# Expert units' rows of a decoder layer turned by transposing DMA transfers instead of by TensorE

### What is the reference?

```python
logits = jnp.einsum('bsd,ed->bse', tgt, Wr) + br
top_v, top_i = jax.lax.top_k(logits, 2)
top_w = jax.nn.softmax(top_v, axis=-1)
router_w = jnp.sum(jax.nn.one_hot(top_i, 8) * top_w[..., None], axis=-2)
h = jax.nn.relu(jnp.einsum('bsd,efd->bsef', tgt, W1) + b1)   # W1: 8 x 512 x 128
o = jnp.einsum('bsef,edf->bsed', h, W2) + b2                 # W2: 8 x 128 x 512
tgt2 = jnp.einsum('bsed,bse->bsd', o, router_w)
y = _layer_norm(tgt + tgt2, gamma, beta)
x = _layernorm(x + y)
```

### Which lines change?

SP now issues two transposing DMA transfers for each unit, one for each 128 rows, straight from the unit's buffer to `xuT`, which has four buffers instead of two. The two new ones lie in `x1T`, the two old ones where they were. PE's transposes, the PSUM banks for them and DVE's copies are gone, and so are their semaphores. On SP a unit's transposes stand behind the load of the unit two further on, and they wait for the load of their own unit and for the up multiplication four units back. PE waits for a unit's two transfers before its up multiplication.

```diff
--- before.py
+++ after.py
@@ -39,6 +39,7 @@
     RW = D + 16
     PR = 8
     XD, OD, KD = 5, 6, 8
+    XT = 4
     FIRST_FINAL = EARLY_UNITS + 5
     FINAL_STEP = 3
     PADS = 4 * TB + 1
@@ -376,7 +377,9 @@
         halves = floats.bitcast(F16)
         ou = [floats[:, first + 2 * D * n:first + 2 * D * (n + 1)].rearrange("p (s d) -> p s d", s=2)
               for first in (0, 1280) for n in range(OD // 2)]
-        xuT = [halves[:, 1536 + 2 * U * n:1536 + 2 * U * (n + 1)].rearrange("p (a t) -> p a t", a=2) for n in range(2)]
+        xuT_more = x1T[:].rearrange("p a b -> p (a b)").bitcast(F16).rearrange("p (n a t) -> p n a t", n=2, a=2)
+        xuT = [xuT_more[:, n] for n in range(XT - 2)] + [
+            halves[:, 1536 + 2 * U * n:1536 + 2 * U * (n + 1)].rearrange("p (a t) -> p a t", a=2) for n in range(2)]
         h_hi, h_lo = ([halves[:, 4096 + FC * U * n:4096 + FC * U * (n + 1)].rearrange("p (c t) -> p c t", c=FC)
                        for n in part] for part in ((0, 1), (2, 3)))
         rows2 = W2_raw[:].rearrange("p a b -> p (a b)")
@@ -418,8 +421,7 @@
         tab_ready = ctx.enter_context(nc.semaphore("tab_ready"))
         unit_in = [ctx.enter_context(nc.semaphore(f"unit_in{n}")) for n in range(XD)]
         ids_ready = ctx.enter_context(nc.semaphore("ids_ready"))
-        t_psum = ctx.enter_context(nc.semaphore("t_psum"))
-        xuT_ready = ctx.enter_context(nc.semaphore("xuT_ready"))
+        xuT_in = [ctx.enter_context(nc.semaphore(f"xuT_in{n}")) for n in range(XT)]
         h_psum = ctx.enter_context(nc.semaphore("h_psum"))
         h_hi_ready = ctx.enter_context(nc.semaphore("h_hi_ready"))
         h_lo_ready = ctx.enter_context(nc.semaphore("h_lo_ready"))
@@ -515,9 +517,9 @@
 
             return 0 <= u - 3 < T - 1
 
-        def turned_bank(j):
-
-            return 4 + j if j < 2 else 7
+        def turned_over(eng, j):
+
+            eng.wait_ge(xuT_in[j % XT], 32 * (j // XT + 1))
 
         def sent_by(eng, j):
 
@@ -589,10 +591,24 @@
             def load_unit(j):
 
                 if j >= XD:
-                    sp.wait_ge(t_psum, j - XD + 1)
+                    turned_over(sp, j - XD)
                     sp.wait_ge(ids_ready, j - XD + 1)
                 row = sp.value_load(unit_tab[0:1, 0, j:j + 1], min_val=0, max_val=UNUSED)
                 sp.dma_start(xu[j % XD], xs[bass.ds(row, U), :].rearrange("(s p) r -> p s r", p=P)).then_inc(unit_in[j % XD], 16)
+
+            def turn_over(j):
+
+                sp.wait_ge(unit_in[j % XD], 16 * (j // XD + 1))
+                if j == 0:
+                    after(sp, qkv_copied, B)
+                if j == 2:
+                    after(sp, pv_psum, B - 1)
+                if j >= XT:
+                    sp.wait_ge(h_psum, 2 * (j - XT + 1))
+                rows = xu[j % XD].bitcast(F16)
+                for s in range(2):
+                    sp.dma_start_transpose(xuT[j % XT][:, :, s * P:(s + 1) * P], rows[:, s, 0:2 * D]
+                                           ).then_inc(xuT_in[j % XT], 16)
 
             def load_rows(t):
 
@@ -614,16 +630,24 @@
             sp.wait_ge(tab_ready, 1)
             for j in range(NUS[0]):
                 load_unit(j)
+                if j >= 2:
+                    turn_over(j - 2)
+            for j in range(NUS[0] - 2, NUS[0]):
+                turn_over(j)
             for t in range(T - 2, T):
                 posted_by(sp, t)
             sp.wait_ge(tab_ready, 2)
             for j in range(NUS[0], NU):
                 load_unit(j)
+                if j >= NUS[0] + 2:
+                    turn_over(j - 2)
                 if j == FIRST_FINAL + 4:
                     for n in range(EARLY_UNITS - OD, EARLY_UNITS):
                         sent_by(sp, n)
                 if 0 <= j - FIRST_FINAL - 4 < EARLY:
                     load_rows(j - FIRST_FINAL - 4)
+            for j in range(NU - 2, NU):
+                turn_over(j)
             for t in range(EARLY - 1):
                 store_tile(t)
             for n in range(NU - OD, NU):
@@ -1250,29 +1274,11 @@
             project(T - 1)
             cross_turns(b_slot, 1, 2, TB * (T + 1) + 1)
 
-            def turn_over(j):
-
-                pe.wait_ge(unit_in[j % XD], 16 * (j // XD + 1))
-                if j == 0:
-                    after(pe, qmT_ready, B)
-                elif j == 1:
-                    after(pe, kT_ready, B)
-                elif j == 2:
-                    after(pe, att_ready, B)
-                else:
-                    pe.wait_ge(xuT_ready, j)
-                rows = xu[j % XD].bitcast(F16)
-                turned = PS[:, turned_bank(j), 0:U].bitcast(F16).rearrange("p (a s t) -> p a s t", a=2, s=2)
-                for part in range(2):
-                    for s in range(2):
-                        last = pe.transpose(turned[:, part, s, :], rows[:, s, part * D:(part + 1) * D], identh[:])
-                last.then_inc(t_psum, 1)
-
             def up(j, e):
 
-                pe.wait_ge(xuT_ready, j + 1)
+                turned_over(pe, j)
                 need(pe, h_lo_ready, 2 * (j - 1))
-                x_hi, x_lo = xuT[j % 2][:, 0, :], xuT[j % 2][:, 1, :]
+                x_hi, x_lo = xuT[j % XT][:, 0, :], xuT[j % XT][:, 1, :]
                 for c in range(FC):
                     h = PS[:, 2 * (j % 2) + c // 2, (c % 2) * U:(c % 2 + 1) * U]
                     w_hi = W1_hi[:].rearrange("p (e c) f -> p e c f", e=E)[:, bass.ds(e, 1), c, :]
@@ -1311,20 +1317,18 @@
                     pe.wait_ge(rank_read, T)
                     count(T)
 
-            pe.wait_ge(tab_ready, 1)
-            turn_over(0)
-            turn_over(1)
             for j in range(1, TB):
                 one_slot(b_slot, T + 1, j)
+            pe.wait_ge(tab_ready, 1)
             after(pe, p_ready, 2 * B)
+            after(pe, qmT_ready, B)
+            after(pe, kT_ready, B)
             owner_of = {}
             for j in range(NU):
                 if j == NUS[0]:
                     pe.wait_ge(tab_ready, 2)
                 owner_of[j] = pe.value_load(unit_tab[0:1, 1, j:j + 1], min_val=0, max_val=E - 1)
                 up(j, owner_of[j])
-                if j + 2 < NU:
-                    turn_over(j + 2)
                 if 3 <= j < 7:
                     route_last(j - 3)
                 if j > 0:
@@ -2252,13 +2256,6 @@
                 dve.tensor_tensor(ids[:, j % KD, :], xu[j % XD][:, :, D].bitcast(I32), unused_ids[:, j, :], ALU.min
                                   ).then_inc(ids_ready, 1)
 
-            def turn_copy(j):
-
-                dve.wait_ge(t_psum, j + 1)
-                need(dve, h_psum, 2 * (j - 1))
-                dve.tensor_copy(xuT[j % 2].rearrange("p a t -> p (a t)"), PS[:, turned_bank(j), 0:U].bitcast(F16)
-                                ).then_inc(xuT_ready, 1)
-
             def h_low(j, q):
 
                 dve.wait_ge(h_hi_ready, 2 * j + q + 1)
@@ -2304,7 +2301,6 @@
 
             for j in range(2):
                 keep_ids(j)
-                turn_copy(j)
             for j in range(1, TB):
                 one_slot(b_slot, T + 1, j)
             for j in range(NU):
@@ -2312,7 +2308,6 @@
                     h_low(j, q)
                 if j + 2 < NU:
                     keep_ids(j + 2)
-                    turn_copy(j + 2)
                 if j == 0:
                     second_stats(T + 1)
                 if j == 1:
```

### What did one profiled run look like?

How to read it: one execution, slowest core, us unless ns; L and a number is a source line. 1 busy time by engine, 2 the same in 40 slices (tenths; PEclk the granted TensorE clock), 3 DMA queues, 4 the chain that set the end, 5 groups by cost and what they waited for, 6 DMA issues and landing times.

```text
span 773.9 us, 19343 instructions
## 1 busy us (share of the span) xinstructions
PE 616.5 (80%) x6294; PEld 532.2 (69%) x6308; DVE 564.0 (73%) x1708; ACT 471.6 (61%) x966; POOL 480.7 (62%) x655
## 2 busy tenths in 40 slices
PE   2678998999897679999999989986876888977600
PEld 0367887788896568888888878875764777766500
DVE  4988999999955775878878787865545554478765
ACT  4665888888745567777676767744241444445524
POOL 6267777778863555546777776835356555567653
PEclk9799999999999599999999999989888999999955
DMA  6511221212234334333110100002121322342141
GB/s 185 184 15 21 24 23 24 24 24 22 37 80 149 136 124 166 157 137 133 38 31 17 34 18 21 17 24 63 51 67 57 88 64 74 114 131 65 42 129 54
DMA packets 113106, 55.39 MB, mean 72 GB/s; under 512 B 70624, under 2 KB 103840, under 8 KB 113024
## 3 DMA queue, kind: packets, MB, share of 16 engines
q1 hardware_dynamic: 103984, 25.46, 14.6%
q10 hardware_dynamic: 4496, 19.02, 6.3%
q0 software_dynamic: 4544, 9.84, 3.7%
HBM read 21.25 MB, written 33.05 MB: 70 GB/s over the span
## 4 chain that ended last, share of the span: by engine, by line
PE 52%; DVE 17%; issue 12%; ACT 9%; another core or an unknown queue 4%; DMA 2%; POOL 2%; SPq 1%; ACTq 0%; DVEq 0%; POOLq 0%
PE PS L1191 14%; PE PS L988 10%; PE PS L1099 5%; PE PS L1109 4%; DVE PS L1890 3%; DVE W_raw L2265 2%; PE PS L1158 2%; PE PS L1280 2%; PE PS L1282 1%; DMA W_raw<-in_L_ffn_W_dram 1%; PE PS L1297 1%; DVE bn L1843 1%; PE PS L1281 1%; PE PS L1157 1%
## 5 line engine op out<-in xcount | busy, mean ns | idle before, releaser
L988 PE MATMUL PS<-prod,ident 128*128 128x144 f32 x1024 | 137.9, 295 | 8.8 <-DVE hctx L1870 8.5
L988 PEld LDWEIGHTS PS<-prod,ident 128*128 128x128 f32 x1024 | 132.2, 196 | 16.6 <-issue 9.4
L1191 PE MATMUL PS<-W_raw 128*72 128x128 f32 x1024 | 131.1, 283 | 10.4 <-issue 5.9
L759 POOL TENSOR_TENSOR prod<-prod,v 128x2048 f32<-128x2048 f32 x32 | 117.5, 3673 | 32.6 <-ACT prod L1394 32.6
L1191 PEld LDWEIGHTS PS<-W_raw 128*72 128x72 f32 x1024 | 117.2, 148 | 15.7 <-issue 10.3
L879 POOL DMA_INDIRECT ys<-W_raw,ids x78 | 78.5, 1006 | 67.6 <-ACT W_raw L1626 37.7
L2153 DVE TENSOR_REDUCE m<-PS 128x8 f32<-128x1024 f32 x64 | 78.0, 1218 | 44.4 <-PE PS L1109 44.2
L2265 DVE SCALAR_TENSOR_TENSOR W_raw<-PS,W_raw 128x512 f16<-128x512 f32 x78 | 50.7, 685 | 61.8 <-ACT W_raw L1616 46.2
L819 POOL DMA_INDIRECT xs<-Y,spot_u x64 | 64.3, 1005 | 26.8 <-issue 15.0
L1890 DVE TENSOR_REDUCE PS<-pair_sq 128x128 f32<-128x1024 f32 x64 | 75.0, 1218 | 0.0
L1550 ACT ACTIVATE W_raw<-PS 128x1024 f32<-128x1024 f32 x64 | 65.8, 1028 | 14.7 <-remote 11.5
(11 more groups left out here) (320 smaller groups left out, 1551.7 us busy)
## 6 DMA issues: line engine op xcount, KB each, us to landing
xs<-pad ACTq DMA_DIRECT2D x16, 1152.0 KB, 4.6
Y<-xs SPq DMA_DIRECT2D x39, 144.0 KB
W_raw<-ys SPq DMA_DIRECT2D x16, 256.0 KB
W_raw<-in_L_ffn_W_dram SPq DMA_DIRECT2D x1, 2048.0 KB
shuffle<-hctx SPq DMA_DIRECT2D x32, 64.0 KB, 3.0
Y<-shuffle SPq DMA_DIRECT2D x32, 64.0 KB, 1.7
cs<-in_ctx_dram SPq DMA_DIRECT2D x8, 256.0 KB
out_dram<-W_raw SPq DMA_DIRECT2D x8, 256.0 KB, 2.3
```

The source lines that it names most:

```text
L759: pool.tensor_tensor(rows[:, :, 0:D].rearrange("p t (d h) -> p t d h", d=HD), a.broadcast_to((P, H, HD, H)), v.broadcast_to((P, H, HD, H)) ...
L988: last = pe.matmul(PS[:, 6, 0:TC], ident[:], prod2[:, i % 2, TC * t:TC * (t + 1)], start=(t == 0), stop=(t == H - 1))
L1191: last = pe.matmul(PS[0:HO, 7, a * P:(a + 1) * P], v_frame[:, i % 2, a, HO * n:HO * (n + 1)], PT[:, i % 2, 8 * a + n, :], start=(n == 0), ...
```

### What were the times without the change?

| what | value |
| --- | --- |
| time before, median of 3 runs | 775.19 us (768.91 to 775.49) |
| the profiled execution: its own time | 775.59 us |
| the profiled execution: its span | 773.9 us |
| mean granted TensorE clock | 0.921 |
| busy PE, DVE, ACT, POOL | 616.5, 564.0, 471.6, 480.7 us |
| chain that ended last, by engine | PE 52%, DVE 17%, issue 12%, ACT 9% |
| mean DMA traffic | 72 GB/s |

### Faster or slower?

Change in run time: +0.79%.

| kernel | median (range) | runs | ratio to before (95% interval) |
| --- | --- | --- | --- |
| before | 775.15 us (768.91 to 777.63) | 16 | |
| after | 781.12 us (774.50 to 784.08) | 16 | 1.0079 (1.0052 to 1.0106) |

The change makes the kernel slower by 0.8%, 6 us; the interval leaves out 1. The profiled execution after has a span of 777.3 us, against 773.9 us before.

A forecast was written before the change was run, and what follows sets the result against it. The prediction took PE to bound most of the unit loop; it counted PE's busy transposes, 0.41 us x 39 = 16 us, as gained and nothing of its idle time, and forecast 760 us, with a range of 740 to 815.

The forecast's parts named there:

- 16 us of PE's work: Unit loop, PE: the transposes' busy time, 0.41 us a unit x 39 units, counted as gained.
- a transfer that holds up the DMA engines: Unit loop, DMA queue: at 3.5 us a transfer, 7 us a unit, kernel 865 us; slower by over 1% had chance 0.34.
- An outcome within 1%: Whole kernel: a time within 1% of the kernel before, chance 0.12.
- PE is the engine nearest to full: Unit loop, 630 to 675 us: PE busy 40.57 of 45 us, DVE, ACT and POOL about half.
- the idle part: PE's 11.3 us idle before its transposes in 140 us; might move to the low part's waits, nothing counted as gained.
- the busy part: PE's transposes in the unit loop: 12.2 us busy in 140 us, 0.41 us a unit, counted as gained.
- DVE gets back only 0.425 us a unit: Last ten units: DVE sets the pace there and gets back only 0.425 us a unit.
- Two 64 KB transfers take about 3 us a unit of the DMA engines: Unit loop, DMA engines: two added transfers estimated at about 3 us of a unit's 4.7 us, which fits.
- The share of 0.28: Unit loop, DMA engines: taken as a load's share, beside which the two added transfers had to fit.
- The danger is a transfer of over 2.4 us: Unit loop, DMA queue: two such transfers outlast a unit; slower by over 1% had chance 0.34.
- Near the first units nothing is lost: Start of the unit loop: no loss, as PE still has attention work then.
- With four buffers the transfers run some 14 us ahead: Unit loop: transfers run about three units, 14 us, ahead, which hides their latency.

### Why was the prediction wrong?

The prediction was 760 us, 2% faster, by taking 16 us of PE's work out of a loop that it took to be bound by PE. The kernel became 0.8% slower, 781.12 against 775.15 us. **The main cause is SP's time to issue transposing transfers.** Each holds SP for 1.21 us in the trace, where a plain transfer holds it for 0.40 us; two a unit leave SP no time to spare in a loop of about 4 us a unit: it waits only 17 us between 550 and 730 us, where it waited 121 us in the kernel before. With the transfers left out the kernel took 771.27 us (before: 774.95 us); with table reads on SP in their place, 2.3 us a unit for the transfers' 2.5 us, and none of their data moved, 782.74 us. With one transfer a unit instead of two, it took 768.86 us (before: 773.58 us).

Two terms of the sum failed, and together they make about the 21 us between 760 and 781 us: of the 16 us of gain only 3.7 us were there to be had, and a cost of 9.5 us was not in the sum at all. The time lies within the stated range of 740 to 815 us, but the path that the prediction gave to a slower kernel, a transfer that holds up the DMA engines, isn't the one that was taken; that the range holds the time is luck. An outcome within 1% had the smallest chance, 0.12.

Point by point:

- *PE is the engine nearest to full, busy 40.57 of 45 us, so its work sets the pace.* This step failed. With the transposes put back on PE alone, into a bank that nobody reads, the kernel took 767.29 us, no more than without them. In the profiled executions its loop, from the first unit's up multiplication to the last one's, was as long as without them, 168.0 and 168.3 us. The busy time misled in two ways. A matmul's row on the timeline lasts 0.22 to 0.28 us, but the next one starts long before it ends. These are PE's first rows of an up and of a down multiplication in the kernel after:

```profile
649.66 0.28 PE L1286 MATMUL PS<-x1T,W_hi 128*128 128x256 f16 x1
649.78 0.27 PE L1287 MATMUL PS<-x1T,W_hi 128*128 128x256 f16 x1
649.89 0.27 PE L1288 MATMUL PS<-x1T,W_lo 128*128 128x256 f16 x1
...
650.98 0.22 PE L1299 MATMUL PS<-b_rows,sel 128*128 128x128 bf16 x1
651.03 0.22 PE L1303 MATMUL PS<-W_hi,W_raw 128*128 x1
651.09 0.22 PE L1304 MATMUL PS<-W_hi,W_raw 128*128 x1
```

  They start every 0.11 and 0.055 us. A unit's 12 and 26 matmuls need 12 x 0.11 + 26 x 0.055, about 2.8 us at this rate, and a unit took 3.8 us in the mean of that stretch. The four transposes were counted too high in the same way: in one unit of the kernel before they start at 642.75 us, and the next matmul follows at 642.97 us, 0.22 us later and not 0.41. And a unit goes in a ring, up on PE, the high part on ACT, the low part on DVE, down on PE, in which PE waits for DVE. When the transposes went, PE's 11.3 us of idle time ahead of them became 12.3 us ahead of the down multiplications. The prediction named this as a possibility and put it on the idle part only; it held for the busy part as well.
- *DVE gets back only 0.425 us a unit, which was left out of the sum.* The copies, or PE's wait for them, were the part that counted; no run parts the two. Putting both back, on top of the transposes, cost 6.1 us (773.38 against 767.29 us). All in all the turning, given away, is worth 3.7 us, with neither transposes nor copies nor transfers, and not 16.
- *Two 64 KB transfers take about 3 us a unit of the DMA engines, which fits.* That it fits was right, and the size was too large: the queue's share rose by 0.6 us a unit, with 288 packets a transfer and not 2048. The share of 0.28 that was set beside it is that of all transfers of the core, and not of the loads alone. No cost of the traffic can be seen, since the kernel that only kept SP busy with table reads was as slow.
- *The danger is a transfer of over 2.4 us.* The limit was sought on the DMA engines; it lies on the sequencer that issues. This step failed: the sum had no term for SP's time, 2 x 1.21 us a unit beside the 1.4 us that SP spends on a unit anyway, against a pace of about 4 us. No row before the change gave the issue time of a transposing transfer, but the chances should have held a rival for it.
- *Near the first units nothing is lost.* From unit 0 to unit 13 the loop took 69.5 us, and 65.2 us in the kernel before. No run tells whether that is the change: the same stretch took 63.4 us with one transfer a unit and 68.4 us in the run without transfers that has the transposes and copies back.
- *With four buffers the transfers run some 14 us ahead, which hides their latency.* That is true only of a queue with time to spare. SP was done issuing for unit 13 9.4 us ahead of its up multiplication (610.27 and 619.69 us), for unit 27 only 1.7 us (671.00 and 672.67 us): in between SP took 4.3 us a unit and PE 3.8 us. So the loss came late. Of the 8.4 us by which the loop is longer than without transfers (176.7 and 168.3 us), 6.5 us lie behind unit 27. SP also issues the loads of the finished tiles' rows, and the first came so late that DVE waited 6.1 us. Putting these loads two units earlier gave 779.01 us: DVE's wait went, and PE's waits for the transfers grew from 2.0 to 15.9 us.

The Trainium skill, "Advanced Engine Details and Errata", section "X-Bar Transpose (TRN2)", says that transposing DMAs on TRN2 are as fast as regular ones. For the moving of data the traces here don't speak against it: the transfers added 5.12 MB and 24.6 us of 16 engines to SP's queue, 208 GB/s, and all that the queue moved before came to 25.46 MB in 113.0 us, 225 GB/s. For the issue on SP they do, with 1.21 against 0.40 us, and that was what counted. The Trainium skill, "DMA: Bandwidth & Descriptors", section "Issuing engines are not separate DMA queues", calls the sequencer's time to start a DMA usually small relative to the DMA itself. Here it is not: 2.4 us of issue a unit stand beside 0.6 us of the DMA engines.

One thing stays open. The loop's own pace of nearly 4 us a unit, with neither PE, DVE, ACT nor SP full in the kernel before, is explained only in part by the ring. And the differences are small against what isn't explained: in the profiled executions the loop starts at 550.4 us without transfers and at 546.5 us with PE's transposes put back, with the same program ahead of it. So the 3.7 and 6.1 us that the turning is worth are rough figures; the cost of the transfers is larger than that.

### What carries over to other kernels?

Before work is moved to the DMA queues, count the issue time on the sequencer that starts them, for each transfer and in the order of its program, and compare it with the loop's pace; here a queue that was half empty took one transfer a unit for nothing that could be measured, and two for 1.2% of the kernel. An engine that the profile shows as 90% busy may have much more than 10% of its time free. Here, at the distances between the starts of its matmuls, PE had work for about 3.0 us of a unit's 4.0 us in the kernel before, a quarter of its time free by this estimate. Look at the distance between the starts of its matmuls, and at which wait ends last, before its work is counted as gained. When a queue is full, look also at what else stands behind in it, such as here the loads of finished rows. And look at the end of the loop: transfers that start ahead hide a full queue until the lead is used up.

### What did the runs show of the hardware?

- A DMA_TRANSPOSE of 64 KB held SP for 1.21 us (medians 1206 and 1232 ns), a DMA_DIRECT2D of 144 KB for 0.40 us (397 ns). Whether this goes by the transfer or by its blocks wasn't tried. In one transfer of the kernel after, the 256 packets of 256 bytes (of 288, the others are of 4 bytes) started behind the end of its issue (678.28 us, with the issue from 676.89 to 678.09 us) and within 0.7 us.
- In every kernel here the unit loop has places at which 0.7 or 1.4 us go by from one matmul's start to the next, for no reason that the profile names; these rows are of the kernel after:

```profile
653.31 0.22 PE L1304 MATMUL PS<-W_hi,W_raw 128*128 x1 [0.74 <-issue]
654.03 0.22 PE L1305 MATMUL PS<-W_lo,W_raw 128*128 x1 [0.50 <-issue]
654.76 0.28 PE L1286 MATMUL PS<-W_raw,W_hi 128*128 128x256 f16 x1 [0.52 <-issue]
```

  The longest stretch of this kind lies at 585 to 603 us, where such steps follow one another with one to three matmuls between; POOL issues ten indirect DMAs in a row there. The three rows are the kernels before, after, and without transposing transfers:

```profile
585.00:603.00 18.00, 10.53 (x92) 7.66 (x90) 7.61 (x30) 4.45 (x11) 12.17 (x14) 0.72 0.14 49
```

```profile
585.00:603.00 18.00, 9.39 (x65) 5.82 (x63) 6.85 (x26) 3.42 (x8) 11.16 (x12) 0.59 0.20 57
```

```profile
585.00:603.00 18.00, 8.74 (x71) 5.06 (x69) 6.69 (x23) 3.42 (x8) 12.33 (x14) 0.67 0.15 52
```

  PE issues 65 to 92 matmuls in 18 us there; in the kernel after it issues 65, and 422 in 45 us later. By these figures the stretch costs about 10 us in each of the kernels, an estimate, and that is more than all that this change moved. Its cause wasn't tried.
